# Spreading the softmax reciprocal through DRAM and ScalarE copies instead of matmuls, with a reordered step

### What is the reference?

```python
def cin(inputs, params):                       # inputs (512, 40, 32), two layers, G = 40, then 200
    res = inputs
    for wq, wk, wv, cw in params:
        phi = einsum('bfk,bgk->bkfg', inputs * wk, res * wq)
        alpha = softmax(phi, axis=2)           # over f
        x = alpha * transpose(inputs * wv, (0, 2, 1))[:, :, :, None]
        out = einsum('bkc,cj->bjk', x.reshape(B, 32, -1), cw[0])      # j = 200
        outs.append(out); res = out
    return concatenate(outs, axis=1).sum(axis=-1)
e = stack([tbl_f[ids[:, f]] for f in range(40)], axis=1)
h = concatenate([cin(e), dense_ctx], axis=1)
y = relu(relu(h @ W_top1 + b_top1) @ W_top2 + b_top2) @ W_top3
```

### What was edited?

- The reciprocal `rz` is no longer spread by matmuls. SyncE stores it to DRAM with each row written eight times, waits for that to land, and loads it back in two halves into `r_rows`; ScalarE copies a quarter at a time into `ps_r`.
- `tick` has seven rounds: TensorE's last two sums over the fields (8 and 9) close step t and no longer open step t + 1; `sum_k` of the first half stands in one piece before them.
- The fourth normalisation is done in the next step, right behind the reciprocal, and `t_f`, `m_f` follow it there; the last group of layer 0's product (`layer1(o, 3)`) and the copy of its result move into the next step as well.
- SyncE stores a step's `scr_s` rows at the end of its `tick`, no longer at its start. The 48 image stores of a half are spread evenly, 12 in each of parts 4 to 7 (before: 8, 16, 16, 8).
- GpSimd writes `vst` one step later; two waits of the preparation on VectorE move or are added.

```diff
+A_FROM = PEEL // 2
+A_EACH = A_STORES // (PEEL - A_FROM)
...
+                if part >= A_FROM:
                     rows = scr_d[SEG * h:SEG * h + SEG].rearrange("s (k x) -> s k x", k=KL)
-                    for m in A_PARTS[part]:
-                        for u in range(U):
-                            x = m * WROW + u * BLK * F
-                            sp.dma_start(rows[:, :, x:x + F].rearrange("s k f -> k s f"),
-                                         a_split[KL * u:KL * u + KL, A_OF[m]]).then_inc(a_out, 16)
+                    for i in range(A_EACH * (part - A_FROM), A_EACH * (part - A_FROM + 1)):
+                        m, u = divmod(i, U)
+                        x = m * WROW + u * BLK * F
+                        sp.dma_start(rows[:, :, x:x + F].rearrange("s k f -> k s f"),
...
             def tick(c, h, t, par, part=None):
-                b = t - 2
+                b = t - 1
                 if on(c, b):
 
-                    sp.wait_ge(s_sb, after(c, b, 1, 1))
+                    sp.wait_ge(rz_ready, after(c, b, 1, 1))
+                    sp.dma_start(scr_r, rz[:].unsqueeze(1).to_broadcast([P, F8, G])).then_inc(r_out, 16)
+                    sp.wait_ge(r_out, after(c, b, 16, 16))
                     sp.sem_inc(sp_turn, 1)
-                    for q in range(Q):
-                        row = b % STEPS + K * q if isinstance(b, int) else b + K * q
-                        dst = scr_s[bass.ds(chunk_of(c, b), 1), :, bass.ds(row, 1)]
-                        dst = dst.rearrange("o (t x) b g -> x (o t) (b g)", t=GT)
-                        sp.dma_start(dst[0:K], s_st[K * q:K * q + K, 0].rearrange("p (t n) -> p t n", t=GT)).then_inc(s_out, 16)
-                        sp.dma_start(dst[K:F], s_st[K * q:K * q + F8, 1].rearrange("p (t n) -> p t n", t=GT)).then_inc(s_out, 16)
+                    sp.wait_ge(rrep_ready, after(c, b, 4, 0))
+                    sp.sem_inc(sp_turn, 1)
+                    for kh in range(KH):
+                        sp.dma_start(r_rows[:].rearrange("p (q h) g -> p h q g", h=KH)[:, kh],
+                                     scr_r.rearrange("(q h k) e g -> h (k e) q g", q=Q, h=KH)[kh]).then_inc(r_in[kh], 16)
                 b = t + 1
...
+
+                    sp.wait_ge(s_sb, after(c, b, 1, 1))
+                    sp.sem_inc(sp_turn, 1)
+                    for q in range(Q):
...
+                    if not early(c, h, 2):
+                        dve.wait_ge(b_seq, after(c, SEG * (h - 1), KB, 0))
                     then(nc.vector.tensor_reduce(hi1, a1_f[:], AX.X, ALU.max))
...
                     prior()
+                    if not early(c, h, 1):
+                        dve.wait_ge(a_out, chunks(c, 2 * 16 * A_STORES, h * 16 * A_STORES))
...
+                def normalise(b, e, r):
+
+                    kh, qh = divmod(r, 2)
+                    dve.wait_ge(rrep_ready, after(c, b, 4, r + 1))
+                    e = e[:, kh * FG:kh * FG + FG, 2 * qh:2 * qh + 2, :].rearrange("p g q n -> p g (q n)")
+                    nc.vector.tensor_tensor(e, e, ps_r[qh][:, 0:2 * G].unsqueeze(1).to_broadcast([P, FG, 2 * G]),
+                                            ALU.mult).then_inc(norm_done, 1)
 
                 if on(c, m):
 
                     dve.wait_ge(z_ready, after(c, m, 1, 1))
                     dve.wait_ge(rrep_ready, after(c, m, 4, 0))
                     nc.vector.reciprocal(rz[:], ps_z[:, 0:G]).then_inc(rz_ready, 1)
-                normalise(0)
-                normalise(1)
+                if on(c, k):
+                    normalise(k, ex[par], 3)
+                if on(c, o):
...
+                def spread(b, r):
+
+                    kh, qh = divmod(r, 2)
+                    act.wait_ge(r_in[kh], after(c, b, 16, 16))
+                    act.wait_ge(norm_done, after(c, b, 4, r - 1))
+                    nc.scalar.copy(ps_r[qh][:, 0:2 * G].rearrange("p (q g) -> p q g", q=2),
+                                   r_rows[:].rearrange("p (q h) g -> p h q g", h=KH)[:, kh, 2 * qh:2 * qh + 2]
+                                   ).then_inc(rrep_ready, 1)
+
                 if on(c, l):
                     turned(0)
                 if on(c, n):
                     exps(0, 1)
+                if on(c, o):
+                    act.wait_ge(main_done, after(c, o, TG, TG))
+                    act.wait_ge(z0_ps, after(c, o, 1, 0))
+                    nc.scalar.copy(out0[:], ps_o[:, 0:J]).then_inc(out0_ready, 1)
+                if on(c, l):
...
-                if on(c, n):
-                    exps(6, 7)
-
+                if on(c, n):
                     exps(8, 9, 10)
-
+                if on(c, m):
+                    spread(m, 0)
+                    spread(m, 1)
+
+                if on(c, n):
...
-                if on(c, n):
                     exps(14, 15, 16)
-
+                if on(c, m):
+                    spread(m, 2)
+
+                if on(c, n):
                     exps(17, 18, 19)
+                if on(c, m):
+                    spread(m, 3)
...
-                def spread(kh):
-
-                    if kh == 0:
-                        pe.wait_ge(rz_ready, after(c, m, KR, KR))
-                    pe.wait_ge(norm_done, after(c, m, 4, 2 * kh))
-                    for i in range(2):
-                        for qh in range(2):
-                            rows = slice(ROW_T * qh, ROW_T * qh + ROW_T)
-                            mm = nc.tensor.matmul(ps_r[qh][:, i * G:i * G + G], rsel[rows, i, kh, :], rz[rows, :],
-                                                  start=True, stop=True)
-                            if i == 1:
-                                mm.then_inc(rrep_ready, 1)
...
                     logits(0, 1)
-                if on(c, m):
-                    sum_f(m, ex[1 - par], 8)
-                    sum_f(m, ex[1 - par], 9)
+                if on(c, o):
+                    layer1(o, 3)
+                if on(c, l):
+                    turn(1)
+                if on(c, n):
+                    logits(2, 3)
+                    sum_f(n, ex[par], 0)
+
+                if on(c, l):
+                    turn(2)
+                if on(c, n):
+                    logits(4, 5)
+                    sum_f(n, ex[par], 1)
+
+                if on(c, l):
+                    turn(3)
+                if on(c, n):
+                    logits(6, 7)
+                if on(c, l):
+                    layer1(l, 0)
+                if on(c, n):
+                    sum_f(n, ex[par], 2)
                 if on(c, k):
                     sum_k(k, par, 1, range(Q))
                 if on(c, o):
@@ -849,61 +890,30 @@
...
-                    spread(0)
-                if on(c, l):
-                    turn(1)
-                if on(c, n):
-                    logits(2, 3)
-                    sum_f(n, ex[par], 0)
-
-                if on(c, l):
-                    turn(2)
-                if on(c, n):
...
-                if on(c, n):
-                    logits(6, 7)
-                if on(c, l):
-                    layer1(1)
-                if on(c, n):
-                    sum_f(n, ex[par], 2)
-
-                if on(c, m):
-                    spread(1)
                 if on(c, n):
                     logits(8, 9, 10)
                 if on(c, l):
-                    layer1(2)
+                    layer1(l, 1)
                 if on(c, n):
                     sum_f(n, ex[par], 3)
 
                     logits(11, 12, 13)
                 if on(c, l):
-                    layer1(3)
+                    layer1(l, 2)
                 if on(c, n):
```

More of the change, by code:

```diff
@@ L82 @@
 KR = 1
-ROW_T = 2 * K
 KPREP = 16
@@ L176, in cin_pipeline @@
         rz = sb("rz", [P, G])
+        r_rows = sb("r_rows", [P, U, G])
         vst = [sb(f"vst{i}", [P, U * FG * VW]) for i in range(2)]
@@ L213, in cin_pipeline @@
         rz_ready = sem("rz_ready")
+        r_out = sem("r_out")
+        r_in = [sem(f"r_in{i}") for i in range(KH)]
         rrep_ready = sem("rrep_ready")
@@ L296, in _ @@
                 sp.dma_start(wq1[K * q:K * q + K], wq1_t).then_inc(consts_in, 16)
-            for dst, src in ((ident, ident_c), (zsel, zsel_c), (rsel, rsel_c), (negd, negd_c), (f8sel, f8sel_c),
+            for dst, src in ((ident, ident_c), (zsel, zsel_c), (negd, negd_c), (f8sel, f8sel_c),
                              (onesq, onesq_c), (cw0_sb, cw0)):
@@ L375, in tick @@
                                  scr_t[1 - par].rearrange("(u k) m g -> (k m) u g", k=KL)).then_inc(t_in[1 - par], 16)
+                b = t - 2
+                if on(c, b):
+                    sp.wait_ge(s_sb, after(c, b, 1, 1))
+                    sp.sem_inc(sp_turn, 1)
+                    for q in range(Q):
+                        row = b % STEPS + K * q if isinstance(b, int) else b + K * q
+                        dst = scr_s[bass.ds(chunk_of(c, b), 1), :, bass.ds(row, 1)]
+                        dst = dst.rearrange("o (t x) b g -> x (o t) (b g)", t=GT)
```

(123 more changed lines are left out.)

33 lines of the change are left out of this document (12 added, 21 removed).

### Where does the old version spend its time?

One profiled execution on the slowest core, in us unless ns is written; L12 is line 12 of the kernel. 1 busy time (PEld: TensorE's weight loads), 2 busy tenths in 40 slices (PEclk: granted clock), 3 DMA queues, 4 the chain that ended last, 5 costly groups with the idle time before them and its releaser, 6 DMA issues. The chain is left out here.

```text
span 3010.8 us, 93960 instructions
## 1 busy us (share of the span) xinstructions
PE 2828.7 (94%) x34268; PEld 2031.2 (67%) x34268; DVE 2094.7 (70%) x1563; ACT 1648.5 (55%) x3734; POOL 1879.0 (62%) x1489
## 2 busy tenths in 40 slices
PE   0399999999999999999999999999999999999799
PEld 0367777777676777776676777676666777776597
DVE  3477788777787778776787787776787787776300
ACT  0256666666565666665566666665666666665200
POOL 5796655666986666565996656655996656654000
PEclk9899999999999999999999999999999999999899
DMA  3433223322332223322342223322242223322870
GB/s 116 109 78 69 58 72 72 70 67 60 76 75 65 66 61 79 72 58 63 73 80 61 66 68 71 76 56 65 69 80 61 65 70 71 75 62 58 183 168 0
DMA packets 592171, 223.06 MB, mean 74 GB/s; under 512 B 568128, under 2 KB 588688, under 8 KB 590529
## 3 DMA queue, kind: packets, MB, share of 16 engines
q1 hardware_dynamic: 585313, 215.72, 31.3%
q0 software_dynamic: 6560, 3.39, 0.9%
HBM read 137.85 MB, written 91.63 MB: 76 GB/s over the span
## 5 line engine op out<-in xcount | busy, mean ns | idle before, releaser
L648 ACT ACTIVATE ex<-ps_phi 128x400 f32<-128x400 f32 x2560 | 1126.1, 506 | 540.6 <-PE ps_phi L748 531.5
L591 DVE TENSOR_TENSOR ex<-ex,ps_r 128x2000 f32<-128x2000 f32 x512 | 1121.7, 2232 | 200.5 <-PE ps_r L772 200.5
L487 POOL TENSOR_TENSOR reused<-reused 128x1600 f32<-128x1600 f32 x128 | 465.3, 3635 | 598.9 <-DVE reused L610 598.3
L825 PE MATMUL ps_o<-reused,xt 128*128 128x200 f32 (+1 forms) x3328 | 691.7, 343 | 0.0
L748 PE MATMUL ps_phi<-t_rows,reused 128*128 128x200 bf16 x5120 | 648.6, 255 | 8.2 <-DMA t_rows<-scr_t 4.3
L759 PE MATMUL ps_z<-ex,zsel 128*32 128x200 f32 x10240 | 651.9, 345 | 0.0
L748 PEld LDWEIGHTS ps_phi<-t_rows,reused 128*128 128x128 bf16 x5120 | 456.2, 122 | 189.7 <-issue 119.8
L825 PEld LDWEIGHTS ps_o<-reused,xt 128*128 128x128 f32 (+1 forms) x3328 | 541.3, 191 | 34.6 <-issue 30.6
L598 DVE RECIPROCAL rz<-ps_z 128x200 f32<-128x200 f32 x128 | 180.2, 1408 | 390.7 <-PE ps_z L759 390.7
L790 PE MATMUL ps_s<-ex,vst 128*32 128x200 f32 x8192 | 444.9, 335 | 5.4 <-ACT s_st L671 3.1
L814 PE MATMUL ps_phi<-ident,reused 128*128 128x128 f32 (+1 forms) x1664 | 299.0, 294 | 142.9 <-POOL reused L487 133.2
(11 more groups left out here) (71 smaller groups left out, 1730.5 us busy)
## 6 DMA issues: line engine op xcount, KB each, us to landing
t_rows<-scr_t SPq DMA_DIRECT2D x128, 400.0 KB, 3.4
reused<-scr_d SPq DMA_DIRECT2D x512, 80.0 KB
scr_t<-t_split SPq DMA_DIRECT2D x256, 150.0 KB
scr_s<-s_st SPq DMA_DIRECT2D x512, 25.1 KB
scr_t<-t_split SPq DMA_DIRECT2D x128, 100.0 KB
scr_d<-in_blank SPq DMA_DIRECT2D x2, 5140.0 KB, 19.9
scr_d<-a_split SPq DMA_DIRECT2D x432, 20.0 KB
scr_s<-s_st SPq DMA_DIRECT2D x512, 6.3 KB
```

Of the source, the lines that this page charges most:

```text
L487: nc.gpsimd.tensor_tensor(x[:], x[:], v0[:, at(a)].to_broadcast([P, F, F]), ALU.mult).then_inc(x_ready, 1)
L591: nc.vector.tensor_tensor(e, e, ps_r[r % 2][:, 0:2 * G].unsqueeze(1).to_broadcast([P, FG, 2 * G]), ALU.mult).then_inc(norm_done, 1)
L648: nc.scalar.activation(ex[par][:, j, 2 * qh:2 * qh + 2, :].rearrange("p q g -> p (q g)"), slot("p", p)[:, 0:2 * G], ACT.Exp).then_inc(ex_r ...
L825: mm = nc.tensor.matmul(ps_o[:, 0:J], xt[0:w, g, i * P:i * P + P], cw0_sb[0:w, ct, :], start=(ct == 0), stop=(ct == CT - 1))
```

### How long did it take before?

| what | value |
|---|---|
| time, median of 3 (lowest to highest) | 3012.0 us (3010.27 to 3014.4) |
| profiled execution: time, span | 3012.49 us, 3010.8 us |
| busy share: TensorE, VectorE, GpSimd, ScalarE | 94%, 70%, 62%, 55% |
| mean granted clock of TensorE | 0.988 |
| packets of the queue that SyncE feeds, share of 16 DMA engines | 31.3% |
| first transposes of two successive steps start at | 1499.86 us and 1521.37 us |

### Did it help?

Change in run time: +0.61%.

The changed kernel takes 3029.81 us (median of 5, 3023.53 to 3034.05) against 3010.85 us before; the ratio is 1.0061, 95% interval 1.0045 to 1.0076. It is slower by 0.6%: a small difference, but clear of the noise, and not the gain of 4% that was forecast.

What follows compares the result with a forecast made beforehand. The prediction took TensorE, busy 94% of the span, to bound the kernel: 3012 - 244 = 2768 us, plus 40 us for the reciprocal's loop and 80 us for SyncE's queue, about 2888 us, with a range of 2795 to 3020 us.

Steps and rivals of the forecast that it cites:

- TensorE gets 1.9 us per step back: On TensorE: dropping the sixteen passes per step that spread the reciprocal frees 244.1 us, 1.9 us of a 21.5 us step.
- The reciprocal's loop (store, load, copy, two normalisations, sums) costs 0.4 us per step, 40 us: From one step's last sums of z through DRAM to the next: 18 to 20 us, charged 0.4 us per step, 40 us.
- With the image stores SyncE needs 25 us per step: SyncE's queue, parts 4 to 7 of each half: 19 us plus twelve image stores of 0.48 us each makes 25 us.
- 12.1 us of work: SyncE's queue before the change: work in issuing one step's results, diagonals and t, from 1504.66 to 1517.35.
- a new step of 19.6 us: Whole kernel: the step length expected after the change, which the reciprocal's loop and SyncE's queue come close to.
- Of the excess half is absorbed, so 2.5 us in 32 steps, 80 us: SyncE's queue, steps with image stores: some of those 5 us is absorbed; 2.5 us charged in 32 steps, 80 us.
- All other steps gain what TensorE gives up, less the 40 us (2808 us without the image stores): Steps without image stores: TensorE's 244 us saved, less 40 us for the reciprocal's loop; no other loss charged.
- the 2768 us without the 40 us: Whole kernel: the time if TensorE stayed the limit, 3012 - 244 = 2768 us.
- It ends slower if the two transfers together need 14 us: Reciprocal's store and load: at 14 us rather than 9, the loop exceeds 22 us every step, about 3070 us; slower 0.19.
- A late row also holds up the exponentials behind it: ScalarE's list: four more copies, 2 us per step at 55% busy, fit, though a late row there delays the exponentials.
- the 5 to 6.8 us that had been estimated: Reciprocal's store to DRAM: 800 KB estimated at 5 to 6.8 us, since 400 KB land in 3.4 us.

### Why was the prediction wrong?

The main cause: the reciprocal's way through DRAM made every step depend on SyncE's list of issues, and SyncE had no room in it. In 32 of the 128 steps SyncE issues twelve more stores, the image stores, just ahead of the reciprocal's store. It then goes out 6.4 us late on average, ScalarE's copy and the exponentials behind it are late, and TensorE waits for them: 109 us in these steps, none before. They take 24.7 us and took 20.9 us. Without the image stores the changed kernel takes 0.960 of the time before, with them 1.006; leaving the same stores out of the kernel before gives 0.998. With their number kept and their bytes cut to a sixteenth it still takes 1.002: it is the time of issuing them. The mechanism was in the prediction, its size was not.

- *TensorE gets 1.9 us per step back.* Right for the plain steps, those without image stores or other added work: 20.7 us became 18.7 us. With the new order alone, the matmuls kept, they took 20.4 us, so 1.7 us of it are the matmuls and 0.3 us the order.
- *The reciprocal's loop (store, load, copy, two normalisations, sums) costs 0.4 us per step, 40 us.* Too high, and 0.4 us in 128 steps would be 51 us. In the plain steps the issue of the load follows that of the store by 4.7 us, a half load lands in 3.3 us (median), and TensorE is busy throughout, so no such loss shows.
- *With the image stores SyncE needs 25 us per step.* Right: 24.7 us. What it called 12.1 us of work held a wait of 2.5 us for the stores of t. The excess over a plain step was put too low, though: it was counted over a new step of 19.6 us, worked out from one step of 21.5 us, where the mean step was 20.9 us. The plain step fell to 18.7 us, so the excess is 6.0 us and not 5.
- *Of the excess half is absorbed, so 2.5 us in 32 steps, 80 us.* This step failed. A plain step leaves SyncE 1.3 us of 18.6 us, and the reciprocal's store heads its next turn, so a late end of one turn is a late start of the next chain. The 32 steps fell by 4.1 us each when the stores were left out, and the kernel by 138 us, not 80 us: 58 us of the miss.
- *All other steps gain what TensorE gives up, less the 40 us (2808 us without the image stores).* This failed too, outside the loop steps. With the image stores left out the kernel took 0.960 of 3011, that is 2891 us: 83 us more, or 123 us more than the 2768 us without the 40 us. About 35 us of the 123 are the last step, 49.1 us long in that kernel where it took 15.6 us before: the reciprocal waits behind 5.6 MB of loads for the next stage, and the prediction did not look at the end of the queue. Issued after it, those loads made the last step 18.4 us and the dense stage 21 us longer, and the kernel took 1.008 of the time before, so that move won nothing back. Some 57 us are the 38 written-out steps (and those at the end) that have no image stores ahead of them: they took 20.5 us, against 20.9 us before. Some 50 us are the 32 steps that had the image stores: 22.0 us where GpSimd also issues its gathers, 19.0 us elsewhere. The loop steps and the start gained some 27 us more than forecast. With the spread given back to TensorE the steps with gathers are also slower than their fellows (22.4 against 20.3 us; before the change 21.0 and 20.8), so 2 of these 3 us are a price of the new order. In the traces TensorE stands idle there in front of GpSimd's product (3.64 us in one such step); that the gathers hold the product up is read from the trace and was not isolated.
- *It ends slower if the two transfers together need 14 us.* They did not, in all but the last two steps: from the store's issue to the load's it took at most 7.1 us. The kernel ended slower another way, by the queue ahead of them.
- *A late row also holds up the exponentials behind it.* Named, but put at nothing in the sum. This is the way by which the late rows reached TensorE: over the whole kernel it waited 147.8 us for exponentials ahead of its logits, and 2.9 us before.
- Left out altogether: idle time costs TensorE its clock. With the new order and the spreading matmuls in place TensorE is busy for 2790.3 us; without their 244 us that would be 2546 us. It is 2643.3 us, at a mean granted clock of 0.956 instead of 0.987, and 2591.8 us at 0.973 with the image stores left out. So up to 97 us of TensorE's time is a second price of the same stalls, and the image stores account for 52 us of it, within their 138 us. The Trainium skill, page "TensorE: Matmul & The Clock Gate", "Why this matters for your kernels", says that idle gaps between bursts bring the clock back to 1.2 GHz; the trace agrees, four transposes behind a gap of 3.64 us took 1.11 us and not 0.66 us, at a granted clock of 0.53.

With the spread given back to TensorE and all else of the change kept the kernel took 0.991 of the time before. The new order was worth having; taking the spreading matmuls off TensorE (244 us, 8% of the span) in this way was not. Whether it pays with the image stores, or the reciprocal's transfers, issued by another engine than SyncE was not tried.

The Trainium skill, page "Perfetto Trace Analysis", "What "DMA-bound" means", counts among the cases of a DMA-bound kernel that the sequencer's track of the issuing engine is solid with DMA slices. The trace agrees in the main: with the image stores issued right behind the reciprocal's store, SyncE stood still for 3.9 of 23.9 us in one place, and elsewhere for no more than 0.6 us at a time. The page names large descriptors as what matters there. Here the number of transfers did: cutting a store from 256 packets to 16 of the same 80 bytes left an issue at about 0.5 us. Larger packets were not tried.

### What carries over to other kernels?

- Before a result is sent through DRAM inside a loop, add up the issuing engine's list for a step, the issues and the waits that stand in it, and compare it with the new, shorter step. Where it is full, issues ahead of the transfer cost most of their time in every step that has them: here twelve issues, 6.4 us together, cost 4.1 us a step.
- An engine that had slack because nothing waited for it loses the slack once something does; transfers that were nearly free (5 us in all) then cost 138 us.
- Follow a late result to the engine that limits the kernel: here through a copy in ScalarE's list, and the exponentials behind it, to TensorE.
- Read steps by kind: a mean over all would have shown 0.6% and hidden 2 us gained in nearly half of the steps and 4 us lost in a quarter of them. Look at the last step apart, where the next stage's loads already stand in the queue.

### What did the runs show of the hardware that was not expected?

- The time of issuing a transfer hardly depended on its size: twelve stores of 20 KB took SyncE 5.79 and 7.06 us, twelve of 1.25 KB 5.45 and 6.71 us (means over all groups 6.4 and 6.0 us). Right behind the issue of an 800 KB store twelve of 20 KB took 7.2 to 9.6 us, where they took 5.8 to 7.5 us otherwise; why they are slower there was not tried.
- From the issue of the 800 KB store to that of its load it took 4.6 to 4.7 us in the plain steps, below the 5 to 6.8 us that had been estimated from a 400 KB load of 3.4 us, and up to 7.1 us in the written-out steps; what lengthens it there was not traced. Behind 5.6 MB of loads on the same queue the same took 32.6 us. The Trainium skill, page "DMA: Bandwidth & Descriptors", "Queues, rings and completion order", says that descriptors are consumed in ring order on each DMA engine, which fits.
- With the DMA engines' share at 54.5%, up from 31.3%, and 143 GB/s, up from 74 GB/s, 400 KB loads landed no later than before (`r_rows` 3.3 us, `t_rows` before 3.4 us, medians), so no price of the doubled traffic shows in the median.
